# Gathered attention on Trainium2: one semaphore for each gather, early small groups of scales, later statistics

## The chip, the cores and the metric

The kernel runs on one core of a Trainium2 chip. The metric is the device time of one execution in microseconds (us); the kernel before took 2165.13 us in the median of three executions (2162.35 to 2165.2). Times of single instructions come from one further execution that the hardware profiler recorded.

## The reference

Eight stages follow each other on the same activations, 128 sequences of 64 tokens with 128 channels, which makes 64 tiles of 128 tokens (two sequences each): attention L0a, mixture L0f, attention L1a, L1f, L2a, the routed SwiGLU mixture L2f, attention L3a, and the mixture of attentions L3f. The change concerns only the stage that joins the end of L2f with L3a:

```python
x = x + w_routed * y[place]             # L2f: each token fetches its expert's row
xhat = layernorm(x)                     # over the 128 channels
s = xhat @ ctx.T * scale + mask         # L3a: one head, within a sequence of 64
o = softmax(s) @ ctx                    # keys and values are the same context
x = x + (layernorm(o) * gamma + beta)
# L3f begins with the mean and variance of this new x
```

## The kernel before

Each stage is a block in which every engine has its own list of instructions, written out by loops over an index i. Instructions of different engines are ordered by semaphores alone; between stages stands a barrier of all engines at which the semaphores are cleared. There is no planner: the order on an engine is the order of the text.

`gather_attention` (from L1937) is a software pipeline over the 64 tiles. `at(i, lag)` gives the tile u = i - lag if there is one; so in pass i an engine works on the tile i - lag of each of its parts. `group_at(i, lag, size)` gives the first tile of a group at the pass u + lag. Rings have four slots (`RING` = 4), PSUM tiles two.

- **SP** issues the loads, in order: the mask of eight tiles at lag 2 (256 KB, L1999, one buffer), the keys `kT` of one tile at lag 8 (64 KB, L2003), and the values `v` at lag 12 (64 KB, L2006). Keys wait until the scores of the tile four before are done, values until PV of the tile four before is done, the mask until the last mask was used.
- **POOL** issues one indirect DMA per tile that gathers the routed rows (L2017), 24 passes ahead; then adds beta to four tiles at lag 16 (L2023), and multiplies four normalised outputs by gamma and adds them to x at lag 43 (L2029, L2033).
- **PE** has in each pass the transpose of probabilities (lag 16, L2042), the scores (lag 14: mask, L2050, then keys, L2054), PV (lag 18, L2063) and the transpose of xhat (lag 12, L2069).
- **ACT** has the exponentials (15), copies (13, 17, 19), xhat (lag 11, L2093) and three of four normalised outputs (lag 39, L2099).
- **DVE** adds up the tile (lag 0, L2122) and takes its statistics (L2148), takes statistics of the output (lag 20, L2136), reduces the scores (lag 14, L2161), makes the mask (lag 11, L2174), normalises each fourth output (lag 39, L2180) and takes statistics of the new x (lag 44, L2184). Between these stand the steps of `RootScales` (L1885 to L1932): 17 or 18 small instructions, spread over three passes, that make mean and inverse root for a group: 8 tiles of x (lag 8), 16 of the output (lag 36), 16 of the new x (lag 60). The scales of the new x are what the next stage reads.

The gathers share two semaphores, one for the even and one for the odd groups of eight: DVE's wait for one tile of a group is a wait for all eight.

Of the kernel before, what the change touches and what calls it, by code (L numbers as in the profile page):

```python
# [17 lines left out]
P = 128  # L18
# [1850 lines left out]
class RootScales:  # L1869

    def __init__(self, name, sems, stats, tmp, rstd, nmr, made, factor, eps, den=None):
        self.stats, self.rstd, self.nmr, self.made, self.factor, self.eps, self.den = (stats, rstd, nmr, made, factor,
                                                                                       eps, den)
        self.mean, self.diff, self.var, self.root, self.den_eps = (tmp[:, j, :] for j in range(5))
        self.step = sems(name + "_step")
        self.head = 3 if den is None else 4
        self.turn = self.head + 13

    def behind(self, dve, n, k):
        wait(dve, self.step, self.turn * n + self.head + k)  # L1880

    def moments(self, dve, u, n):
        mean_e, m2_e, mean_o, m2_o = (self.stats(u)[:, :, j] for j in (1, 2, 4, 5))
# [4 lines left out]
        if self.den is not None:  # L1888
            den = self.den(u)
# [3 lines left out]
    def between(self, dve, n):  # L1893
# [4 lines left out]
    def total(self, dve, n):  # L1898
# [3 lines left out]
    def variance(self, dve, n):  # L1902
# [7 lines left out]
    def seed(self, dve, n):  # L1910
# [4 lines left out]
    def squared(self, dve, n, k):  # L1915
# [4 lines left out]
    def scaled(self, dve, n, k):  # L1920
# [3 lines left out]
    def refined(self, dve, u, n, k):  # L1924
        self.behind(dve, n, 6 + 3 * k)
        out = self.root if k < 2 else self.rstd(u)
# [3 lines left out]
    def shift(self, dve, u, n):  # L1930
        self.behind(dve, n, 13)
        dve.scalar_tensor_tensor(out=self.nmr(u), in0=self.mean, scalar=-0.5, in1=self.rstd(u), op0=ALU.mult,  # L1932
# [3 lines left out]
def gather_attention(c, name, sems, r, ctx_dram, ctxT, mask, gamma, beta, scale):  # L1936
# [3 lines left out]
    LAST, AHEAD = 20, 24  # L1940
    with ExitStack() as octx:
        o_all = octx.enter_context(nc.sbuf_tensor(name + "_o_all", [P, NT, P + 1], F32))
        with ExitStack() as ctx:
# [8 lines left out]
            xs, tmp = sb("x_stats", [P, GR, 6]), sb("x_tmp", [P, 5, GR])  # L1952
# [8 lines left out]
            gathered = [sem(f"gathered{q}") for q in range(2)]  # L1961
# [7 lines left out]
            x_new, x_new_stats, new_scales = sem("x_new"), sem("x_new_stats"), sem("new_scales")  # L1969
            groups = lambda v, size: lambda u: v[:, u:u + size]  # L1970
            of_x = RootScales(name + "_x", sems, lambda u: xs, tmp, groups(c.rstd, GR), groups(c.nmr, GR), scales_made,
                              1.0 / (P * scale * scale), EPS / (scale * scale))
            of_new = RootScales(name + "_new", sems, lambda u: c.stats[:, u:u + GO, :], new_tmp, groups(c.rstd, GO),
                                groups(c.nmr, GO), new_scales, 1.0 / P, EPS)
            of_o = RootScales(name + "_o", sems, lambda u: os, o_tmp, groups(o_rstd, GO), groups(o_nmr, GO), o_scales,
                              1.0 / P, EPS, lambda u: o_all[:, u:u + GO, P])
# [18 lines left out]
            def _(sp):  # L1995
                for i in range(NT + LAST):
# [7 lines left out]
                    for u, s in at(i, 12):  # L2004
# [5 lines left out]
            def _(pool):  # L2010
                pool.memset(v[:, :, :, P:P + 1], 1.0).then_inc(ones_made, 1)
                for i in range(-AHEAD, NT + 44):
                    for t, q in at(i, -AHEAD):
                        n = t // GR
                        if t % GR == 0 and n >= 2:
                            pool.wait_ge(gathered[n % 2], 16 * GR * (n // 2))
                        pool.indirect_dma_start(r.xhat[:, t, :], None, r.sorted_y,  # L2017
                                                bass.IndirectOffsetOnAxis(ap=r.place[:, t:t + 1], axis=0)
                                                ).then_inc(gathered[n % 2], 16)
# [5 lines left out]
                    for u, n in four_at(i, 43):  # L2025
# [46 lines left out]
            def _(act):  # L2072
                for i in range(NT + 40):
# [16 lines left out]
                    for u, s in at(i, 11):  # L2090
                        wait(act, scales_made, u // GR + 1)
# [3 lines left out]
                    for u, s in at(i, 39):  # L2095
                        if u % GT == GT - 1:
                            continue
                        wait(act, o_scales, u // GO + 1)
# [4 lines left out]
            def _(dve):  # L2103
                for i in range(NT + 47):
                    for u, n in group_at(i, 8):
                        wait(dve, x_stats, u + GR)
                        of_x.moments(dve, u, n)
                    for u, n in group_at(i, 36, GO):
                        wait(dve, o_stats, u + GO)
                        of_o.moments(dve, u, n)  # L2110
                    for u, n in group_at(i, 60, GO):
                        wait(dve, x_new_stats, u + GO)
                        of_new.moments(dve, u, n)
                    for which, lag, size in ((of_x, 9, GR), (of_o, 37, GO), (of_new, 61, GO)):
                        for u, n in group_at(i, lag, size):
                            which.squared(dve, n, 0)
                    for which, lag, size in ((of_x, 10, GR), (of_o, 38, GO), (of_new, 62, GO)):
                        for u, n in group_at(i, lag, size):
                            which.refined(dve, u, n, 1)
                    for u, s in at(i, 0):  # L2120
                        wait(dve, gathered[u // GR % 2], 16 * GR * (u // GR // 2 + 1))
# [3 lines left out]
                    for which, lag, size in ((of_x, 8, GR), (of_o, 36, GO), (of_new, 60, GO)):  # L2125
                        for u, n in group_at(i, lag, size):
                            which.between(dve, n)
                    for which, lag, size in ((of_x, 9, GR), (of_o, 37, GO), (of_new, 61, GO)):
                        for u, n in group_at(i, lag, size):
                            which.scaled(dve, n, 0)  # L2130
                    for which, lag, size in ((of_x, 10, GR), (of_o, 38, GO), (of_new, 62, GO)):
                        for u, n in group_at(i, lag, size):
                            which.squared(dve, n, 2)
# [3 lines left out]
                    for which, lag, size in ((of_x, 8, GR), (of_o, 36, GO), (of_new, 60, GO)):  # L2137
                        for u, n in group_at(i, lag, size):
                            which.total(dve, n)
                    for which, lag, size in ((of_x, 9, GR), (of_o, 37, GO), (of_new, 61, GO)):  # L2140
                        for u, n in group_at(i, lag, size):
                            which.refined(dve, u, n, 0)
                    for which, lag, size in ((of_x, 10, GR), (of_o, 38, GO), (of_new, 62, GO)):
                        for u, n in group_at(i, lag, size):
                            which.scaled(dve, n, 2)
                    for u, s in at(i, 0):
                        wait(dve, x_summed, u + 1)
                        dve.bn_stats(xs[:, u % GR, :], c.x[:, u, :]).then_inc(x_stats, 1)  # L2148
                    for which, lag, size in ((of_x, 8, GR), (of_o, 36, GO), (of_new, 60, GO)):
                        for u, n in group_at(i, lag, size):  # L2150
                            which.variance(dve, n)
                    for which, lag, size in ((of_x, 9, GR), (of_o, 37, GO), (of_new, 61, GO)):
                        for u, n in group_at(i, lag, size):
                            which.squared(dve, n, 1)
                    for which, lag, size in ((of_x, 10, GR), (of_o, 38, GO), (of_new, 62, GO)):
                        for u, n in group_at(i, lag, size):
                            which.refined(dve, u, n, 2)
# [5 lines left out]
                    for which, lag, size in ((of_x, 8, GR), (of_o, 36, GO), (of_new, 60, GO)):  # L2163
                        for u, n in group_at(i, lag, size):
                            which.seed(dve, n)
                    for which, lag, size in ((of_x, 9, GR), (of_o, 37, GO), (of_new, 61, GO)):
                        for u, n in group_at(i, lag, size):
                            which.scaled(dve, n, 1)
                    for which, lag, size in ((of_x, 10, GR), (of_o, 38, GO), (of_new, 62, GO)):
                        for u, n in group_at(i, lag, size):  # L2170
                            which.shift(dve, u, n)
                    for u, n in group_at(i, 11):
# [3 lines left out]
                    for u, s in at(i, 39):  # L2176
                        if u % GT < GT - 1:
                            continue
                        wait(dve, o_scales, u // GO + 1)
# [463 lines left out]
```

## Time and profile before

| what | value |
| --- | --- |
| median of three executions | 2165.13 us |
| the profiled execution, its own time | 2163.45 us |
| its span, first to last instruction | 2161.7 us |
| mean granted clock of TensorE | 0.922 of full speed |
| busy share of the span: PE, DVE, ACT, POOL | 88%, 76%, 63%, 51% |
| the stage `gather_attention`, about | 1646 to 1836 us |

The busy shares are averages over eight stages. In the page's forty slices the stage is the one stretch in which the granted clock of TensorE is 5 of 10. A wait is idle time of an engine just before an instruction, with what ended it; it costs something only where this engine is what the end of the stage waits for.

### The profile page before, as it was taken

The numbers are of one execution on the slowest core, as the hardware profiler recorded it, in microseconds if no ns is written. First come the engines' busy times: TensorE is split into PE (matmuls) and PEld (weight loads), VectorE is DVE, ScalarE is ACT, GpSimd is POOL, SyncE is SP. The second block draws the span as 40 slices with busy tenths as digits, with TensorE's granted clock in tenths as the row PEclk, the third lists the DMA queues.
The fourth block names the chain that finished last, engine by engine and source line by source line (L and its number), as shares of the span: only waits on it lengthen the run. The fifth ranks groups of instructions, "written<-read, shape, count | busy, mean of one in ns | idle before, by whom it ended". The sixth has DMA issues, their size and how long they took to land. (4 is left out here: it accounts for less than half of the span.)

```text
span 2161.7 us, 87133 instructions
## 1 busy us (share of the span) xinstructions
PE 1907.0 (88%) x32111; PEld 1451.2 (67%) x32111; DVE 1634.0 (76%) x3631; ACT 1364.7 (63%) x3729; POOL 1102.9 (51%) x1286
## 2 busy tenths in 40 slices
PE   4999987989999979999989995999993973799998
PEld 3777754757777758888866663787772431677776
DVE  5888877866777768888856667677663786599998
ACT  3777766656555546666545554567772753599997
POOL 4666632862333315555557772755775754233332
PEclk9999986999999989999999997999996555799999
DMA  4211112000000011000001110113442520000000
GB/s 118 50 48 48 48 36 56 4 7 18 13 15 13 13 54 58 0 0 0 0 23 34 33 30 14 49 60 101 143 144 73 146 71 21 2 17 15 15 15 21
DMA packets 174358, 87.98 MB, mean 41 GB/s; under 512 B 70892, under 2 KB 168840, under 8 KB 174216
## 3 DMA queue, kind: packets, MB, share of 16 engines
q1 hardware_dynamic: 161576, 62.31, 10.7%
q0 software_dynamic: 7296, 21.38, 3.3%
q10 hardware_dynamic: 5344, 2.43, 0.5%
q8 instruction: 84, 1.38, 0.3%
q14 instruction: 58, 0.48, 0.1%
HBM read 66.13 MB, written 19.93 MB: 40 GB/s over the span
## 5 line engine op out<-in xcount | busy, mean ns | idle before, releaser
L1453 POOL TENSOR_TENSOR L1f_hl<-L1f_h,L1f_hh 128x512 fp32r<-128x512 f32 x128 | 167.2, 1307 | 126.1 <-DVE L1f_hh L1465 125.8
L1414 ACT ACTIVATE L1f_h<-L1f_H,L1f_w_b 128x512 f32<-128x512 f32 x192 | 131.9, 687 | 104.0 <-PE L1f_H L884 98.0
L383 POOL TENSOR_TENSOR L1a_wide<-L1a_flat,head_of_row 128x512 f32<-128x512 f32 x64 | 66.6, 1040 | 200.0 <-ACT L1a_flat L579 157.5
L383 POOL TENSOR_TENSOR L3f_wide<-L3f_flat,head_of_row 128x512 f32<-128x512 f32 x64 | 66.7, 1042 | 190.1 <-PE L3f_S L451 167.6
L1465 DVE CAST L1f_hh<-L1f_h 128x512 fp32r<-128x512 f32 x192 | 128.1, 674 | 31.5 <-ACT L1f_h L1414 30.4
L605 DVE TENSOR_REDUCE L1a_mx<-L1a_S 128x16 f32<-128x1024 f32 x64 | 78.4, 1225 | 80.2 <-PE L1a_S L451 80.2
L1800 ACT ACTIVATE L2f_both_act<-L2f_both_A 128x512 f32<-128x512 f32 x114 | 68.2, 598 | 93.0 <-PE L2f_both_G L884 92.2
L1831 DVE TENSOR_TENSOR L2f_both_h<-L2f_both_G,L2f_both_act 128x512 f32<-128x512 f32 x114 | 78.2, 686 | 63.8 <-ACT L2f_both_act L1800 63.3
L383 POOL TENSOR_TENSOR L0a_wide<-L0a_flat,head_of_row 128x512 f32<-128x512 f32 x64 | 66.5, 1040 | 85.2 <-ACT L0a_xhat L592 77.6
L605 DVE TENSOR_REDUCE L0a_mx<-L0a_S 128x16 f32<-128x1024 f32 x64 | 78.4, 1225 | 39.1 <-PE L0a_S L451 39.1
L1737 POOL TENSOR_TENSOR L2f_both_hl<-L2f_both_h,L2f_both_hh 128x512 fp32r<-128x512 f32 x66 | 85.5, 1296 | 31.4 <-ACT L2f_both_hh L1805 26.7
L1260 ACT ACTIVATE L0f_parts<-L0f_psA,L0f_w_logits 128x128 f32<-128x128 f32 x256 | 73.0, 368 | 38.5 <-PE L0f_psA L1319 38.5
L718 POOL TENSOR_TENSOR L2a_wide<-L2a_flat,head_of_row 128x512 f32<-128x512 f32 x64 | 66.5, 1040 | 45.6 <-ACT L2a_still L810 34.0
L830 DVE COPY_PREDICATED L2a_weights<-L2a_mask_raw,L2a_S 128x1024 f32<-128x1024 int32 x64 | 85.7, 1339 | 3.7 <-PE L2a_S L746 3.7
L605 DVE TENSOR_REDUCE L3f_mx<-L3f_S 128x16 f32<-128x1024 f32 x64 | 78.4, 1224 | 11.3 <-PE L3f_S L451 7.4
L1303 DVE SCALAR_TENSOR_TENSOR x_all<-L0f_psD,L0f_w_logits,x_all 128x128 f32<-128x128 f32 x256 | 69.1, 344 | 20.8 <-PE L0f_psD L1319 20.8
L1718 POOL DMA_INDIRECT sorted_x<-L2f_w_xhat_all,L2f_w_place x64 | 69.4, 1084 | 24.5 <-issue 19.2
L620 DVE TENSOR_TENSOR L1a_less_max<-L1a_S,L1a_mx 128x1024 f32<-128x1024 f32 x64 | 78.4, 1225 | 4.5
L620 DVE TENSOR_TENSOR L0a_less_max<-L0a_S,L0a_mx 128x1024 f32<-128x1024 f32 x64 | 78.4, 1224 | 4.5
L402 PE MATMUL L0a_PT<-ident,L0a_less_max 128*128 128x128 f32 x512 | 77.0, 273 | 1.4 <-ACT L0a_probs_T L558 1.4
L402 PE MATMUL L1a_PT<-ident,L1a_less_max 128*128 128x128 f32 x512 | 76.9, 273 | 1.4 <-ACT L1a_probs_T L558 1.4
L620 DVE TENSOR_TENSOR L3f_less_max<-L3f_S,L3f_mx 128x1024 f32<-128x1024 f32 x64 | 77.9, 1217 | 0.1
(520 smaller groups left out, 6804.2 us busy)
## 6 DMA issues: line engine op xcount, KB each, us to landing
L0a_mask_raw<-mask SPq DMA_DIRECT2D x256, 32.0 KB
sorted_x<-L1f_zero SPq DMA_DIRECT2D x4, 1408.0 KB, 12.3
L2f_both_xhat<-sorted_x SPq DMA_DIRECT2D x22, 256.0 KB, 3.8
sorted_y<-L2f_both_y_out SPq DMA_DIRECT2D x22, 256.0 KB, 4.0
L0a_ctxT<-ctx_T SPq DMA_DIRECT2D x64, 64.0 KB
L1a_ctxT<-ctx_T SPq DMA_DIRECT2D x64, 64.0 KB
L1a_mask_raw<-mask SPq DMA_DIRECT2D x256, 0.1 KB
L2a_ctxT<-ctx_T SPq DMA_DIRECT2D x64, 64.0 KB
```

What stands on the lines that cost most here:

```text
L383: pool.tensor_tensor(wide[:, s], flat[:, s, :].rearrange("p (b n) -> p b n", b=B2).unsqueeze(2).broadcast_to([P, B2, 4, S]), c.head_of_row ...
L402: mm = pe.transpose(psPT[:, P * gj:P * gj + P], less[:, s % 2, h:h + 2, :].rearrange("p h k -> p (h k)"), c.ident[:, :])
L605: dve.tensor_reduce(mx[:, s, :].rearrange("p (g j) -> p g j", j=4), S4, AX.X, ALU.max).then_inc(max_made, 1)
L620: dve.tensor_tensor(less[:, s % 2].rearrange("p (g j) k -> p g j k", j=4), S4, mx4.unsqueeze(3).broadcast_to([P, 4, 4, S]), ALU.subtract). ...
L830: dve.copy_predicated(W[:, s].rearrange("p (g j) n -> p g j n", j=4), M_raw[:, s, :].unsqueeze(1).unsqueeze(1).broadcast_to([P, 4, 4, S]), ...
L1260: last = act.activation(parts[:, t % 4, j, :], psA[:, t % 2, j, :], ACT.Copy, scale=c.logits[:, t, HALF + j:HALF + j + 1])
L1414: act.activation(h[:, q % 3, :], psH[:, q % 2, :], ACT.Relu, bias=b1[:, q:q + 1]).then_inc(h_kept, 1)
L1453: pool.tensor_tensor(hl[:, q % 3, :], h[:, q % 3, :], hh[:, q % 3, :], ALU.subtract).then_inc(hl_pool, 1)
L1465: dve.tensor_copy(hh[:, q % 3, :], h[:, q % 3, :]).then_inc(hh_made, 1)
L1718: pool.indirect_dma_start(r.sorted_x, bass.IndirectOffsetOnAxis(ap=r.place[:, t:t + 1], axis=0), r.xhat[:, t, :], None).then_inc(scattered ...
L1737: pool.tensor_tensor(hl[:, p, :], h[:, p, :], hh[:, p, :], ALU.subtract).then_inc(hl_made, 1)
L1831: dve.tensor_tensor(h[:, q, :], psG[:, z, :], act_sb[:, q, :], ALU.mult).then_inc(h_made, 1)
```

## The change

Gathers get eight semaphores in turn, so that a tile waits for its own; POOL waits before a gather for the one eight before. Scales of x come in groups of 4, 4, 8, 8 and so on, and those of the output and of the new x in groups of 16, 16, 16, 8, 8; the statistics' ring for x has 16 places. The steps of a group start in the pass behind its last tile (`sized_at`). For all parts of the pipeline with lags of 11 to 20, `at` gives tiles 0 to 7 four passes earlier, then nothing for four passes, then tile 8 in its old pass. Values are loaded at lag 9 in place of 12, the mask is made at lag 6 in place of 11; keys stay at lag 8. The statistics of the new x, and with them its scales, come eight passes later (lag 52). For the last 16 tiles the addition to x moves from POOL to DVE (lag 44, four instructions on 128x512). `RootScales` only learns the size of a group; its instructions are the same.

```diff
+    X_SIZES, O_SIZES = (4, 4) + (8,) * (NT // 8 - 1), (16,) * (NT // 16 - 1) + (8, 8)
+    EARLY, HOLD, LATE, NORM = 4, 8, 16, 10
-    LAST, AHEAD = 20, 24
+    LAST, AHEAD, FETCHES = 20, 24, 8
...
-            xs, tmp = sb("x_stats", [P, GR, 6]), sb("x_tmp", [P, 5, GR])
+            xs, tmp = sb("x_stats", [P, GO, 6]), sb("x_tmp", [P, 5, GO])
...
-            gathered = [sem(f"gathered{q}") for q in range(2)]
+            gathered = [sem(f"gathered{q}") for q in range(FETCHES)]
...
             def at(i, lag):
-                if 0 <= i - lag < NT:
-                    yield i - lag, (i - lag) % RING
+                u = i - lag
+                if NORM < lag <= LAST and u < 2 * EARLY:
+                    u = u + EARLY if u < EARLY else NT
+                if 0 <= u < NT:
+                    yield u, u % RING
...
+            def sized_at(i, lag, sizes):
+
+                u = 0
+                for n, size in enumerate(sizes):
+                    if i == u + size - 1 + lag:
+                        yield u, size, n
+                    u += size
+
+            def group_of(t, sizes):
+                return next(n for n, u in enumerate(itertools.accumulate(sizes)) if t < u)
...
-                    for u, s in at(i, 12):
+                    for u, s in at(i, 9):
                         wait(sp, o_done, u - 3)
                         sp.dma_start(v[:, s, :, 0:P], ctx_dram[u * P:(u + 1) * P, :].rearrange("(b t) d -> t b d", b=B2)
...
-                        n = t // GR
-                        if t % GR == 0 and n >= 2:
-                            pool.wait_ge(gathered[n % 2], 16 * GR * (n // 2))
+                        if t >= FETCHES:
+                            pool.wait_ge(gathered[t % FETCHES], 16 * (t // FETCHES))
                         pool.indirect_dma_start(r.xhat[:, t, :], None, r.sorted_y,
                                                 bass.IndirectOffsetOnAxis(ap=r.place[:, t:t + 1], axis=0)
-                                                ).then_inc(gathered[n % 2], 16)
+                                                ).then_inc(gathered[t % FETCHES], 16)
...
-                        pool.wait_ge(o_scaled, n + 1)
-                        pool.wait_ge(x_based, n + 1)
-                        pool.tensor_tensor(x4, x4, o4, ALU.add).then_inc(x_new, 1)
+                        if u < NT - LATE:
+                            pool.wait_ge(o_scaled, n + 1)
+                            pool.wait_ge(x_based, n + 1)
+                            pool.tensor_tensor(x4, x4, o4, ALU.add).then_inc(x_new, 1)
...
-                for i in range(NT + 47):
-                    for u, n in group_at(i, 8):
-                        wait(dve, x_stats, u + GR)
-                        of_x.moments(dve, u, n)
-                    for u, n in group_at(i, 36, GO):
-                        wait(dve, o_stats, u + GO)
-                        of_o.moments(dve, u, n)
-                    for u, n in group_at(i, 60, GO):
-                        wait(dve, x_new_stats, u + GO)
-                        of_new.moments(dve, u, n)
+                for i in range(NT + 48 + HOLD):
+                    for u, size, n in sized_at(i, 1, X_SIZES):
+                        wait(dve, x_stats, u + size)
+                        of_x.moments(dve, u, size, n)
+                    for u, size, n in sized_at(i, 21, O_SIZES):
+                        wait(dve, o_stats, u + size)
+                        of_o.moments(dve, u, size, n)
+                    for u, size, n in sized_at(i, 45 + HOLD, O_SIZES):
+                        wait(dve, x_new_stats, u + size)
+                        of_new.moments(dve, u, size, n)
...
-                        wait(dve, gathered[u // GR % 2], 16 * GR * (u // GR // 2 + 1))
+                        wait(dve, gathered[u % FETCHES], 16 * (u // FETCHES + 1))
...
-                    for u, n in group_at(i, 11):
+                    for u, n in group_at(i, 6):
                         wait(dve, m_loaded, 16 * (n + 1))
...
-                    for u, s in at(i, 44):
-                        wait(dve, x_new, u // GT + 1)
+                    for u, n in four_at(i, 44):
+                        if u >= NT - LATE:
+                            x4 = c.x[:, u:u + GT, :]
+                            wait(dve, o_scaled, n + 1)
+                            wait(dve, x_based, n + 1)
+                            dve.tensor_tensor(x4, x4, o_all[:, u:u + GT, 0:P], ALU.add).then_inc(x_new_late, 1)
+                    for u, s in at(i, 44 + HOLD):
+                        if u >= NT - LATE:
+                            wait(dve, x_new_late, (u - NT + LATE) // GT + 1)
+                        wait(dve, x_new, min(u, NT - LATE - 1) // GT + 1)
                         dve.bn_stats(c.stats[:, u, :], c.x[:, u, :]).then_inc(x_new_stats, 1)
```

## Rows read from the trace of the kernel before

**Rows 1.** Stretches: bounds, length, busy PE, PEld, DVE, ACT, POOL (x count), clock, DMA share, GB/s.

```profile
1646.10:1836.00 189.90, 111.31 (x768) 57.37 (x768) 130.28 (x620) 95.29 (x369) 120.14 (x113) 0.50 0.29 79
1680.00:1700.00 20.00, 18.95 (x133) 9.79 (x133) 14.74 (x77) 14.61 (x58) 15.55 (x17) 0.50 0.51 137
1740.00:1760.00 20.00, 17.37 (x120) 9.04 (x121) 20.00 (x94) 15.27 (x63) 10.19 (x9) 0.50 0.27 74
```

**Rows 2.** Waits, 1640 to 1836: us in total, times, longest.

```profile
DVE x_all L2122 <- DMA L2f_w_xhat_all<-sorted_y,L2f_w_place: 25.7, 3, 17.4
...
DVE ln_stats L2184 <- POOL x_all L2033: 21.8, 6, 11.2
```

**Rows 3.** POOL in order of time: start, us, line, out<-in, count, [idle before].

```profile
1647.09 0.96 POOL L2017 DMA_INDIRECT L2f_w_xhat_all<-sorted_y,L2f_w_place  x1 [0.59 <-issue]
...
1655.88 0.94 POOL L2017 DMA_INDIRECT L2f_w_xhat_all<-sorted_y,L2f_w_place  x1 [0.30 <-issue]
...
1698.39 1.28 POOL L2023 TENSOR_TENSOR x_all<-x_all,L3a_w_beta 128x512 f32<-128x512 f32 x1
...
1735.52 1.20 POOL L2029 TENSOR_TENSOR L3a_o_all<-L3a_o_all,L3a_w_gamma 128x512 f32<-128x512 f32 x1
1736.79 1.17 POOL L2033 TENSOR_TENSOR x_all<-x_all,L3a_o_all 128x512 f32<-128x512 f32 x1
```

**Rows 4.** DVE in order of time: tiles 0, 8, 16, 22, 44; new statistics.

```profile
1658.43 0.35 DVE L2122 SCALAR_TENSOR_TENSOR x_all<-L2f_w_xhat_all,L2f_w_w_routed,x_all 128x128 f32<-128x128 f32 x1 [17.38 <-DMA L2f_w_xhat_all<-sorted_y,L2f_w_place]
...
1668.61 0.35 DVE L2122 SCALAR_TENSOR_TENSOR x_all<-L2f_w_xhat_all,L2f_w_w_routed,x_all 128x128 f32<-128x128 f32 x1 [5.06 <-DMA L2f_w_xhat_all<-sorted_y,L2f_w_place]
...
1679.21 0.35 DVE L2122 SCALAR_TENSOR_TENSOR x_all<-L2f_w_xhat_all,L2f_w_w_routed,x_all 128x128 f32<-128x128 f32 x1 [3.28 <-DMA L2f_w_xhat_all<-sorted_y,L2f_w_place]
...
1687.21 0.34 DVE L2122 SCALAR_TENSOR_TENSOR x_all<-L2f_w_xhat_all,L2f_w_w_routed,x_all 128x128 f32<-128x128 f32 x1
...
1725.97 0.34 DVE L2122 SCALAR_TENSOR_TENSOR x_all<-L2f_w_xhat_all,L2f_w_w_routed,x_all 128x128 f32<-128x128 f32 x1
...
1738.00 0.29 DVE L2184 BATCH_NORM_STATS2 ln_stats<-x_all 128x6 f32<-128x128 f32 x1 [11.17 <-POOL x_all L2033]
```

**Rows 5.** PE in order of time: scores and PV of one step, scores of the next.

```profile
1689.90 0.26 PE L2050 MATMUL L3a_S<-L3a_mask_bias,ident_bf 128*64 128x64 bf16 x2
...
1690.37 0.69 PE L2063 MATMUL L3a_O<-L3a_ctx,L3a_probs_T 64*64 64x129 f32 x4
...
1691.61 0.26 PE L2050 MATMUL L3a_S<-L3a_mask_bias,ident_bf 128*64 128x64 bf16 x2
```

**Rows 6.** SP's queue in order of time: values, then keys of another tile.

```profile
1701.83 0.61 SPq L2006 DMA_DIRECT2D L3a_ctx<-ctx  x1
1702.48 0.59 SPq L2003 DMA_DIRECT2D L3a_ctxT<-ctx_T  x1
```

**Rows 7.** DMA issues: count, KB each, us from issue to landing.

```profile
L2f_both_xhat<-sorted_x SPq DMA_DIRECT2D x22, 256.0 KB, 3.8
...
L1a_w_q<-L_xattn_Wq SPq DMA_DIRECT2D x1, 64.0 KB, 2.3
L1a_w_k<-L_xattn_Wk SPq DMA_DIRECT2D x1, 64.0 KB, 2.1
```

**Rows 8.** DVE in order of time while POOL works without a break.

```profile
1742.69 1.29 DVE L2122 SCALAR_TENSOR_TENSOR x_all<-L2f_w_xhat_all,L2f_w_w_routed,x_all 128x128 f32<-128x128 f32 x1
1743.91 1.22 DVE L1895 SCALAR_TENSOR_TENSOR L3a_x_tmp<-L3a_x_tmp 128x8 f32<-128x8 f32 x1
```

**Rows 9.** DVE in order of time: last reduction of scores, tile 47 normalised, last scale.

```profile
1800.04 0.22 DVE L2161 TENSOR_REDUCE L3a_less_max<-L3a_S 128x1 f32<-128x64 f32 x1
...
1811.13 0.34 DVE L2180 TENSOR_SCALAR L3a_o_all<-L3a_o_all,L3a_o_rstd,L3a_o_nmr 128x128 f32<-128x128 f32 x1
...
1833.87 0.17 DVE L1932 SCALAR_TENSOR_TENSOR ln_neg_mean_rstd<-L3a_new_tmp,ln_rstd 128x16 f32<-128x16 f32 x1
```

**Rows 10.** Page, group of instructions: busy us, mean ns | idle before.

```profile
L1831 DVE TENSOR_TENSOR L2f_both_h<-L2f_both_G,L2f_both_act 128x512 f32<-128x512 f32 x114 | 78.2, 686 | 63.8 <-ACT L2f_both_act L1800 63.3
```

More of the change, by code:

```diff
@@ L1873, in __init__ @@
                                                                                        eps, den)
-        self.mean, self.diff, self.var, self.root, self.den_eps = (tmp[:, j, :] for j in range(5))
+        self.tmp = tmp
         self.step = sems(name + "_step")
@@ L1877, in __init__, with of_size, moments @@
         self.turn = self.head + 13
+    def of_size(self, size):
+        self.mean, self.diff, self.var, self.root, self.den_eps = (self.tmp[:, j, 0:size] for j in range(5))
     def behind(self, dve, n, k):
         wait(dve, self.step, self.turn * n + self.head + k)
-    def moments(self, dve, u, n):
-        mean_e, m2_e, mean_o, m2_o = (self.stats(u)[:, :, j] for j in (1, 2, 4, 5))
+    def moments(self, dve, u, size, n):
+        self.of_size(size)
+        mean_e, m2_e, mean_o, m2_o = (self.stats(u, size)[:, :, j] for j in (1, 2, 4, 5))
         wait(dve, self.made, n)
@@ L2090, in _ @@
                     for u, s in at(i, 11):
[L2091 removed]
+                        wait(act, scales_made, group_of(u, X_SIZES) + 1)
                         wait(act, xT_done, u - 3)
@@ L2143, in _ @@
-                    for which, lag, size in ((of_x, 10, GR), (of_o, 38, GO), (of_new, 62, GO)):
-                        for u, n in group_at(i, lag, size):
-                            which.scaled(dve, n, 2)
+                    for which, lag, sizes in ((of_x, 1, X_SIZES), (of_o, 21, O_SIZES),
+                                              (of_new, 45 + HOLD, O_SIZES)):
+                        for u, size, n in sized_at(i, lag, sizes):
+                            which.total(dve, u, size, n)
@@ new lines, in _ @@
+                    for which, lag, sizes in ((of_x, 2, X_SIZES), (of_o, 22, O_SIZES),
+                                              (of_new, 46 + HOLD, O_SIZES)):
+                        for u, size, n in sized_at(i, lag, sizes):
+                            which.refined(dve, u, size, n, 0)
+                    for which, lag, sizes in ((of_x, 3, X_SIZES), (of_o, 23, O_SIZES),
+                                              (of_new, 47 + HOLD, O_SIZES)):
+                        for u, size, n in sized_at(i, lag, sizes):
+                            which.scaled(dve, u, size, n, 2)
@@ L2155, in _ @@
-                    for which, lag, size in ((of_x, 10, GR), (of_o, 38, GO), (of_new, 62, GO)):
-                        for u, n in group_at(i, lag, size):
-                            which.refined(dve, u, n, 2)
+                        dve.bn_stats(xs[:, u % GO, :], c.x[:, u, :]).then_inc(x_stats, 1)
+                    for which, lag, sizes in ((of_x, 1, X_SIZES), (of_o, 21, O_SIZES),
+                                              (of_new, 45 + HOLD, O_SIZES)):
+                        for u, size, n in sized_at(i, lag, sizes):
+                            which.variance(dve, u, size, n)
@@ new lines, in _ @@
+                    for which, lag, sizes in ((of_x, 2, X_SIZES), (of_o, 22, O_SIZES),
+                                              (of_new, 46 + HOLD, O_SIZES)):
+                        for u, size, n in sized_at(i, lag, sizes):
+                            which.squared(dve, u, size, n, 1)
+                    for which, lag, sizes in ((of_x, 3, X_SIZES), (of_o, 23, O_SIZES),
+                                              (of_new, 47 + HOLD, O_SIZES)):
+                        for u, size, n in sized_at(i, lag, sizes):
+                            which.refined(dve, u, size, n, 2)
```

119 lines of the change are left out of this document (62 added, 57 removed).

## The prediction

> **What bounds the kernel now.** I read the table of stretches first. The stage that the diff touches, from the first gather's set-up to the last new scale, lasts 189.9 us and no engine is busy through it: PE 111, DVE 130, ACT 95, POOL 120 [rows 1]. So it is a chain of waits, and the list of waits says which: DVE waited 25.7 us in three goes for gathered rows and 21.8 us in six for POOL's new x [rows 2]. TensorE's granted clock is 0.50 through the whole stage, its 1.2 GHz level, after an idle stretch before; in the fullest 20 us it was busy for 18.95 and the clock still did not rise [rows 1]. I take the clock as unchanged.
>
> Then I followed each queue in order of time. A "step" below is one pass of the loop index i; in step i DVE adds up tile i, reduces the scores of tile i-14, and so on.
>
> *POOL.* Gather 0 is issued at 1647.09 and gather 7 at 1655.88, so 1.256 us each. The additions of beta begin at 1698.39, behind gather 40. All 64 gathers and the seventh addition of beta come ahead of the first product with gamma (1735.52) and the first addition of new x (1736.79) [rows 3]. POOL waits for nothing on this way.
>
> *DVE.* It adds up tile 0 at 1658.43, when the eighth gather has landed (2.55 us after its issue), stops again for the second and third eight (5.06 and 3.28 us), and is at step 22 at 1687.21 and at step 44 at 1725.97: (1725.97 - 1687.21) / 22 = 1.76 us a step. At the end of step 44 it wants the statistics of new tile 0, which POOL has not made, and stands for 11.17 us until 1738.00 [rows 4].
>
> *PE.* The scores of two neighbouring tiles start at 1689.90 and 1691.61, so a step cannot be under 1.71 us there; from the start of scores to the end of PV in the same step are 1690.37 + 0.69 - 1689.90 = 1.16 us [rows 5].
>
> **The change part by part.**
>
> *Semaphore per gather, small first groups.* Gather u is issued at 1647.1 + 1.256u and lands 2.6 us later; tile 0 is added up at 1649.7 in place of 1658.4. The first scales need four tiles: they are made in step 6, near 1658.4, when before only tile 0 was being added up. From there each step is paced by its gather (1.256 us); steps that hold the scales of a group are hardly longer (steps 16 to 22 had three of them and took (1687.21 - 1679.21) / 6 = 1.33 each [rows 4]). With a landing of 2.9 us, since transfers of keys now run beside it, step 28 is at 1647.1 + 28 x 1.256 + 2.9 = 1685.2; I write 1686. Before, step 28 is at 1687.2 + 6 x 1.76 = 1697.8, so 12 us are gained here. The hole of four steps behind tile 7 costs nothing more: those steps run at the gathers' pace anyway. POOL's wait before each gather is for one issued eight before, 10 us old: nothing; if each cost a hand-over by semaphore, 0.04 us (POOL's sum ends at 1736.79 + 1.17, DVE goes on at 1738.00 [rows 3, 4]), 56 of them would move POOL's end by 2.2 us.
>
> *Values loaded three steps earlier (lag 12 to 9), keys unmoved (lag 8).* This is the part to watch. SP's queue is in order. Keys of tile u+2 now stand right behind the values of tile u, and these wait for PV of tile u-4, which PE does in step u+14. The keys are wanted in step u+16. Before they were issued four steps ahead of their use; now two. From scores to scores two steps on there are: 1.16 us to the end of PV [rows 5], 0.05 for SP's hand-over, 0.65 from one issue of SP to the next [rows 6], the landing L, and another 0.05: 1.91 + L. For L the nearest rows are weight loads of the same 64 KB on the same queue, 2.1 and 2.3 us [rows 7]; I take 2.1, the one of the two that also stands right behind another load. That is 4.0 us for two steps, 2.0 for one: slower than 1.76. Bounds: at or below L = 1.5 nothing changes; the row of 256 KB gives 3.8 [rows 7], 2.85 us a step.
>
> *Mask made in step 6 of its eight in place of 11.* Its 256 KB are issued behind the values too, at PE's step u+6, in which DVE already wants them: DVE stands for up to 3.8 us [rows 7], but scores are reduced two steps ahead of the turn of the probabilities, so I count only 1.2 us per eight steps, for this and for the keys behind the mask together (0 to 3). That is 0.15 a step.
>
> *New statistics eight steps later.* Step 52 is reached at 1686 + 24 x 2.15 = 1737.6. POOL's order up to its first new x is unchanged, so DVE goes on at 1738.0 as before, but from step 52 and not 44: the 11.17 us stall is gone, eight steps won, half of them already lent to the slower steps.
>
> *POOL's heap.* Between then and step 54 POOL has seven operations of some 1.2 us that it did during steps 45 to 52 before. While POOL works, a DVE instruction on two tensors of SBUF takes 1.29 us where it takes 0.34 without [rows 4, 8], and one of only eight columns still 1.22 [rows 8]; steps 53 and 54 hold ten such instructions of the scales of o. I add 4 us to these steps (0 if they slip between, 6 if each waits): steps 53 to 55 end at 1738 + 3 x 2.0 + 4 = 1748. What is left of the scores, 22 steps to the last tile, has one mask: 22 x 2.0 + 1.2 = 45.2, so 1793.2 against 1800.04 [rows 9].
>
> *Smaller last groups, four additions moved from POOL to DVE.* Before, 11.1 us from the last reduction to the normalising of tile 47, then 22.9 to the last scale [rows 9]. After: the scales of 56 to 63 run interleaved with a set of new ones and free of the wait for new x, but under four POOL operations: 10.2. Then POOL must do the product and sum of tiles 44 to 47 and the product of 48 to 51, 0.5 + 3 x 1.22 = 4.2, before DVE's first addition. A turn is now product 1.2 + 0.5 latency + addition 0.69 (the nearest row, 128x512 with one side in PSUM [rows 10]) + two statistics 0.4 = 2.8, against 1.2 + 1.2 + 0.5 + 0.4 = 3.3 with the sum on POOL. The last addition ends at 15.5, since 17 instructions of new scales stand in its way; four statistics 0.8, and two sets of scales, of 48 to 55 and of 56 to 63, at 3.5 each with eight statistics 1.6: 24.4. In sum 34.6 in place of 34.0: the tail is no gain (3 either way).
>
> *The sum.* 1793.2 + 34.6 = 1827.8 against 1834.0: 6.2 us less. The profiled execution took 2163.45 us (its span 2161.7), 1.7 under the median of the three timed, 2165.13. So 2157.2 for it and 2158.9 for a median: I forecast **2159**. Its own range is 2155 to 2163 (L between 2.0 and 2.3).
>
> **The rivals.**
>
> *The keys are not late.* If L is 1.5 to 1.8, the step stays near 1.76, DVE waits for POOL until 1738 in step 52, steps 53 to 55 end at 1747, 22 steps of 1.83 end at 1787.3, and the tail gives 1822: 12 us, **2153**. For it: 2.55 us is what a gather takes with POOL's own handling in it, and loads of keys were never seen to be waited for. Against: both rows of 64 KB are over 2.
>
> *DVE takes it back.* The heap costs its full 6, each later set of scales meets POOL again, and the tail takes 37: 1.5 us left, **2164**, within what can be told from no change. For it: DVE was busy for all 20.0 us of 1740 to 1760 [rows 1]. Against: DVE waits now for scores in most steps, and a wait is where the lock costs nothing. The Trainium skill, SBUF — State Buffer, section "Who interferes with whom", says that an instruction of VectorE with two SBUF inputs and a GpSimd one that reads SBUF exclude each other for the whole instruction, the later one blocked fully. By that rule each of the ten instructions pays a whole POOL operation, which is this rival's full 6 in place of my 4; the trace agrees in kind.
>
> *Slower: keys behind values.* One mechanism, at SP: from L = 2.7 on the step is 2.3, and 46 steps from 1686 with 7 for the heap and the masks end at 1799, no gain; at L = 3.3 the step is 2.6, the scores end at 1812 and the stage at 1847: **2178**. For it: gathers, values and masks share the DMA engines, and the row of 256 KB is 3.8. Against: the DMA share of the fullest 20 us was about half.
>
> That the change doesn't do what it says is part of the second: the first statistics would be early and the end the same.
>
> **How the numbers follow.** Forecast 0.46, keys not late 0.26, DVE takes it back 0.17, slower 0.11. About 0.2%, 4.3 us, can be told from no change: 2160.8 to 2169.5. The forecast's range lies for about two thirds below 2160.8 (0.31), the first rival wholly (0.25): faster 0.56. The rest of the forecast, the second rival and the mild end of the third make 0.34, and 0.10 is slower. The range of 8 in 10 goes from 2150 to 2169: under it lies the far half of the first rival, over it the strong form of the third.
>
> **What would show it.** Right: DVE's first addition near 1650 and step 28 near 1686; waits of PE's scores for ctxT, steps of 2.0 between 1690 and 1735; no 11 us gap, or one under 2 us, ahead of the new statistics; blocked instructions of the scales of o just behind 1738; a tail of 34 us. Wrong: steps of 1.7 and a wait of 10 us for new x (first rival); POOL's first new x later than 1739, which would move everything behind it; a granted clock above 0.50 in the stage.

## The result, and the profile after

The changed kernel takes 2175.88 us (median of 8, 2175.17 to 2179.72); the kernel before, on the same chip, 2165.13 (8, 2162.09 to 2167.41). The ratio is 1.0057 [1.0046, 1.0068]: **slower by 0.6%**, where 2159 was forecast and 2150 to 2169 given. The profiled execution took 2179.01 us, 3.1 over its median, and it comes to the stage 4 us later than that of before, by code that is the same in both: most of this arises in the router of L2f, at 1315 to 1334 us, where the granted clock of TensorE averages 0.81 in place of 1.00. So start times are not compared here but the length of the stage: from the start of DVE's last copy of L2f to the end of the last new scale. Before, that copy starts at

```profile
1640.36 0.69 DVE L1855 COPY L2f_both_y_out<-L2f_both_O 128x512 f32<-128x512 f32 x1 [1.45 <-PE L2f_both_O L1788]
```

and the last scale ends at 1833.87 + 0.17 [rows 9]: 193.7 us. DVE of the changed kernel, in order of time (copy; tiles 0 and 28; reduction of tile 16; a mask; reduction of tile 32; tile 52; first new statistics; last reduction; tile 47 normalised; last scale):

```profile
1644.48 0.69 DVE L1855 COPY L2f_both_y_out<-L2f_both_O 128x512 f32<-128x512 f32 x1 [1.43 <-PE L2f_both_O L1788]
...
1654.38 0.35 DVE L2155 SCALAR_TENSOR_TENSOR x_all<-L2f_w_xhat_all,L2f_w_w_routed,x_all 128x128 f32<-128x128 f32 x1 [9.21 <-DMA L2f_w_xhat_all<-sorted_y,L2f_w_place]
...
1690.61 0.34 DVE L2155 SCALAR_TENSOR_TENSOR x_all<-L2f_w_xhat_all,L2f_w_w_routed,x_all 128x128 f32<-128x128 f32 x1
...
1698.06 0.22 DVE L2203 TENSOR_REDUCE L3a_less_max<-L3a_S 128x1 f32<-128x64 f32 x1 [2.18 <-PE L3a_S L2085]
...
1703.20 1.13 DVE L2219 TENSOR_SCALAR L3a_mask_bias<-L3a_mask_raw 128x512 bf16<-128x512 int32 x1 [4.92 <-DMA L3a_mask_raw<-mask]
...
1737.27 0.23 DVE L2203 TENSOR_REDUCE L3a_less_max<-L3a_S 128x1 f32<-128x64 f32 x1 [1.82 <-PE L3a_S L2085]
...
1753.72 1.40 DVE L2155 SCALAR_TENSOR_TENSOR x_all<-L2f_w_xhat_all,L2f_w_w_routed,x_all 128x128 f32<-128x128 f32 x1
1755.90 0.28 DVE L2237 BATCH_NORM_STATS2 ln_stats<-x_all 128x6 f32<-128x128 f32 x1
...
1815.95 0.23 DVE L2203 TENSOR_REDUCE L3a_less_max<-L3a_S 128x1 f32<-128x64 f32 x1
...
1826.33 0.34 DVE L2225 TENSOR_SCALAR L3a_o_all<-L3a_o_all,L3a_o_rstd,L3a_o_nmr 128x128 f32<-128x128 f32 x1
...
1850.27 0.17 DVE L1945 SCALAR_TENSOR_TENSOR ln_neg_mean_rstd<-L3a_new_tmp,ln_rstd 128x8 f32<-128x8 f32 x1
```

The stage is 1850.44 - 1644.48 = 206.0 us, 12.3 longer (the medians differ by 10.7). Up to step 28 it is ahead, as forecast: 46.1 us after the copy, before 57.4 (step 28 at 1697.80). Then it loses: step 52 is at 1753.72, (1753.72 - 1690.61) / 24 = 2.63 us a step. The wait of 11.17 us ahead of the new statistics [rows 4] is gone, because DVE comes 13.7 us after POOL's first new x (1741.02 + 1.17):

```profile
1741.02 1.17 POOL L2064 TENSOR_TENSOR x_all<-x_all,L3a_o_all 128x512 f32<-128x512 f32 x1
```

The waits of the stage (1639 to 1851; us in total, times, longest) and its stretches (columns of [rows 1]):

```profile
DVE L3a_mask_bias L2219 <- DMA L3a_mask_raw<-mask: 24.0, 6, 4.9
PE L3a_S L2081 <- DMA L3a_ctxT<-ctx_T: 21.1, 18, 2.7
...
DVE x_all L2155 <- DMA L2f_w_xhat_all<-sorted_y,L2f_w_place: 13.3, 6, 9.2
```

```profile
1650.20:1852.40 202.20, 114.01 (x768) 58.69 (x768) 135.72 (x676) 96.94 (x369) 115.56 (x110) 0.50 0.27 74
1700.00:1720.00 20.00, 13.38 (x90) 6.63 (x86) 12.96 (x68) 9.94 (x42) 16.39 (x17) 0.50 0.41 111
```

The 47.5 us of waits of [rows 2] fell to 13.3, and 45.1 us of two new kinds took their place. PE, which was busy for 18.95 of 20 us [rows 1], is so for 13.38. The granted clock is 0.50, the 1.2 GHz level, in both. SP's queue and PE at one such place show both waits at once:

```profile
1698.69 0.61 SPq L2037 DMA_DIRECT2D L3a_ctx<-ctx  x1
1699.34 0.60 SPq L2030 DMA_DIRECT2D L3a_mask_raw<-mask  x1
1699.98 0.59 SPq L2034 DMA_DIRECT2D L3a_ctxT<-ctx_T  x1
```

```profile
1697.95 0.69 PE L2094 MATMUL L3a_O<-L3a_ctx,L3a_probs_T 64*64 64x129 f32 x4
...
1703.64 0.27 PE L2081 MATMUL L3a_S<-L3a_mask_bias,ident_bf 128*64 128x64 bf16 x2 [2.67 <-DMA L3a_ctxT<-ctx_T]
```

PV ends at 1698.64 and lets the values go, the mask behind them is issued 0.65 later, the keys 0.64 after that. DVE has the mask at 1703.20, 3.86 us after its issue and 4.56 after PV; PE has the keys at 1703.64.

### The profile page after: what moved, and what is told of

The parts are those of the page before. It is cut to its first block and busy times, and to the rows that moved or that the text cites. A ratio compares the mean times of both kernels' runs of the same rounds, so it can differ in the third digit from the quotient of the medians.

```text
span 2176.9 us, 87204 instructions
## 1 busy us (share of the span) xinstructions
PE 1913.7 (88%) x32111; PEld 1456.4 (67%) x32111; DVE 1639.4 (75%) x3687; ACT 1366.6 (63%) x3729; POOL 1097.5 (50%) x1282
## 3 DMA queue, kind: packets, MB, share of 16 engines
q1 hardware_dynamic: 161576, 62.31, 10.7%
## 5 line engine op out<-in xcount | busy, mean ns | idle before, releaser
L1718 POOL DMA_INDIRECT sorted_x<-L2f_w_xhat_all,L2f_w_place x64 | 69.5, 1086 | 24.5 <-issue 19.2
## 6 DMA issues: line engine op xcount, KB each, us to landing
sorted_x<-L1f_zero SPq DMA_DIRECT2D x4, 1408.0 KB, 12.3
```

The lines of the kernel that those rows point to most:

```text
L1718: pool.indirect_dma_start(r.sorted_x, bass.IndirectOffsetOnAxis(ap=r.place[:, t:t + 1], axis=0), r.xhat[:, t, :], None).then_inc(scattered ...
```

## The experiments

All medians stand beside runs of the kernel before on the same chip; "stage" is the length defined above, in the one profiled execution.

| kernel | median us | ratio to before [95%] | stage us |
| --- | --- | --- | --- |
| changed kernel | 2175.88 | 1.0057 [1.0046, 1.0068] | 206.0 |
| 1 keys earlier | 2167.58 | 1.0020 [1.0011, 1.0029] | 198.2 |
| 2 mask earlier | 2169.53 | 1.0029 [1.0018, 1.0040] | 199.7 |
| 3 both | 2152.00 | 0.9948 [0.9934, 0.9961] | 183.0 |
| 4 before, values alone | 2185.44 | 1.0104 [1.0089, 1.0120] | 213.4 |
| 5 values back | 2154.01 | 0.9955 [0.9941, 0.9968] | 184.6 |
| 6 as 3, hold 16 | 2153.72 | 0.9947 [0.9933, 0.9961] | 182.2 |
| 7 as 3, end undone | 2145.97 | 0.9920 [0.9907, 0.9934] | 176.5 |
| 8 as 3, first groups undone | 2152.78 | 0.9945 [0.9932, 0.9959] | 182.8 |
| 9 as 3, sums on POOL | 2151.19 | 0.9934 [0.9920, 0.9948] | 180.8 |
| 10 as 3, groups of 16 | 2150.46 | 0.9933 [0.9919, 0.9947] | 178.4 |
| 11 fetch and hold alone | 2147.53 | 0.9917 [0.9903, 0.9931] | 176.4 |
| 12 fetch alone | 2163.66 | 0.9994 [0.9985, 1.0003] | 193.6 |

**1. Keys earlier** (SP's loop).

```diff
-                    for u, s in at(i, 8):
+                    for u, s in at(i, 5):
```

> The changed kernel with the loads of keys three steps earlier on SP, so that keys of tile u+4 and not of u+2 stand behind the values of tile u, as they did in the kernel before. Theory M (the mask is late: its load stands behind values that wait for PE's step u+6, the step in which DVE wants it): the waits of DVE for the mask stay at 4 to 5 us, five of them, the waits of PE's scores for ctxT go, and the time stays near the changed kernel's: 2170 to 2176 us. Theory K (keys behind values are what costs): the steps between two masks go from 2.06 to 1.76 us, 46 of them, and the time falls by 12 us or more, to 2164 or less. Theory P (neither; DVE and GpSimd hold each other up): within 2 us of the changed kernel, with no wait for ctxT left.

Measured 2167.58: 8 us won on the changed kernel, between M (2170 to 2176) and K (2164 or less). PE waits for no keys any more; DVE's waits for the mask stay (waits of the stage; then the reductions of tiles 16 and 32):

```profile
DVE L3a_mask_bias L2219 <- DMA L3a_mask_raw<-mask: 23.6, 6, 4.7
```

```profile
1693.74 0.23 DVE L2203 TENSOR_REDUCE L3a_less_max<-L3a_S 128x1 f32<-128x64 f32 x1 [0.83 <-PE L3a_S L2085]
...
1731.53 0.20 DVE L2203 TENSOR_REDUCE L3a_less_max<-L3a_S 128x1 f32<-128x64 f32 x1
```

Sixteen tiles take 37.8 us, with both waits 39.2 (1737.27 - 1698.06).

**2. Mask earlier.**

```diff
-                for i in range(NT + LAST):
-                    for u, n in group_at(i, 2):
+                for i in range(-2, NT + LAST):
+                    for u, n in group_at(i, -2):
```

> The changed kernel with the load of each mask four steps earlier on SP; keys stay behind the values. Theory M: DVE's waits for the mask (4.3 to 4.9 us, five behind step 22) go, the scores keep a pace of about 2.0 us a step, and step 52 comes near the time at which GpSimd's first new x is there anyway: 2156 to 2163 us. Theory K: the mask's wait was only where the keys' wait showed, the pace stays at 2.5 us a step or more, 2169 to 2175 us. Theory P: within 3 us of the changed kernel.

Measured 2169.53: 6 us won, K's range and not M's. DVE waits for no mask, and PE more for keys: waits, reductions of tiles 16 and 32, and one stretch of SP and PE:

```profile
PE L3a_S L2081 <- DMA L3a_ctxT<-ctx_T: 31.1, 25, 2.8
```

```profile
1699.27 0.23 DVE L2203 TENSOR_REDUCE L3a_less_max<-L3a_S 128x1 f32<-128x64 f32 x1 [1.96 <-PE L3a_S L2085]
...
1737.34 0.23 DVE L2203 TENSOR_REDUCE L3a_less_max<-L3a_S 128x1 f32<-128x64 f32 x1 [2.19 <-PE L3a_S L2085]
```

```profile
1709.24 0.60 SPq L2030 DMA_DIRECT2D L3a_mask_raw<-mask  x1
1709.88 0.58 SPq L2034 DMA_DIRECT2D L3a_ctxT<-ctx_T  x1
...
1719.37 0.59 SPq L2034 DMA_DIRECT2D L3a_ctxT<-ctx_T  x1
```

```profile
1713.04 0.26 PE L2081 MATMUL L3a_S<-L3a_mask_bias,ident_bf 128*64 128x64 bf16 x2 [1.82 <-DMA L3a_ctxT<-ctx_T]
...
1719.23 0.27 PE L2081 MATMUL L3a_S<-L3a_mask_bias,ident_bf 128*64 128x64 bf16 x2
...
1721.82 0.27 PE L2081 MATMUL L3a_S<-L3a_mask_bias,ident_bf 128*64 128x64 bf16 x2 [0.81 <-DMA L3a_ctxT<-ctx_T]
...
1723.53 0.27 PE L2081 MATMUL L3a_S<-L3a_mask_bias,ident_bf 128*64 128x64 bf16 x2
...
1725.99 0.27 PE L2081 MATMUL L3a_S<-L3a_mask_bias,ident_bf 128*64 128x64 bf16 x2 [0.69 <-DMA L3a_ctxT<-ctx_T]
```

Sixteen tiles take 38.1 us. Keys issued at 1719.37 are used at 1721.82: 2.45, so L = 2.40 without the hand-over, and two steps take 1723.53 - 1719.23 = 4.30, what 1.91 + 2.40 says. This place is a little slow: over the eighteen waits of this run for keys behind values the middle one of the same reading is 2.36, so L about 2.3, and the next two steps take 1725.99 - 1721.82 = 4.17. Behind a mask it is 1713.04 - 1709.88 = 3.16.

**3. Both edits**, the two diffs above together.

> Both edits: keys three steps earlier and masks four steps earlier. Theories M and K alike: no wait of DVE for the mask and none of PE for ctxT, a pace of 1.75 us a step as in the kernel before, and DVE meets GpSimd's first new x in step 52 with a wait of some us: 2150 to 2158 us, better than both kernels. Theory P: the other parts of the change cost more than they give, 2166 us or more.

Measured 2152.00, in M's and K's range; P falls. The two waits are gone; reductions of tiles 16 and 32, and the first new statistics:

```profile
1689.01 0.23 DVE L2203 TENSOR_REDUCE L3a_less_max<-L3a_S 128x1 f32<-128x64 f32 x1 [0.51 <-PE L3a_S L2085]
...
1716.35 0.23 DVE L2203 TENSOR_REDUCE L3a_less_max<-L3a_S 128x1 f32<-128x64 f32 x1 [0.82 <-PE L3a_S L2085]
...
1737.50 0.29 DVE L2237 BATCH_NORM_STATS2 ln_stats<-x_all 128x6 f32<-128x128 f32 x1 [9.87 <-POOL x_all L2064]
```

27.3 us for sixteen tiles, 1.71 each. So **neither theory was right alone**: keys late alone cost 10.7 us in sixteen tiles, the mask late alone 10.5, both together 11.9. They lie beside each other: while DVE stands for the mask, the keys land (the fence of SP and PE of the changed kernel: the mask at 1703.20, the keys at 1703.64). Each edit by itself only uncovers the other wait: 8 and 6 us apart, 24 together.

**4. The disputed edit alone, on the kernel before** (SP's values; nothing else).

```diff
-                    for u, s in at(i, 12):
+                    for u, s in at(i, 9):
```

> The kernel before with one edit of the change alone: the values three steps earlier (lag 9 in place of 12), the mask still made in step 11 of its eight. Theory M: no wait for the mask over 1 us; the pace goes from 1.76 to 2.0 us a step, which the wait for new x hides up to step 44, and the 33 steps behind it cost about 8 us: 2171 to 2175 us. Theory K: a pace of 2.5 us, 25 us more, 2185 us or over. Theory P: 2163 to 2168 us, as before.

Measured 2185.44, 1.0% slower: K's figures. PE's scores wait 32.9 us in 29 goes for keys, DVE never for the mask (made in step 11 there). Reductions of tiles 16 and 32:

```profile
1711.75 0.22 DVE L2161 TENSOR_REDUCE L3a_less_max<-L3a_S 128x1 f32<-128x64 f32 x1 [1.89 <-PE L3a_S L2054]
...
1750.92 0.22 DVE L2161 TENSOR_REDUCE L3a_less_max<-L3a_S 128x1 f32<-128x64 f32 x1 [2.50 <-PE L3a_S L2054]
```

39.2 us again, as in the changed kernel: the single number 9 is enough for this pace, here by the keys alone.

**5. The changed kernel with the values back.**

```diff
-                    for u, s in at(i, 9):
+                    for u, s in at(i, 12):
```

> The changed kernel with one edit of the change undone: the values again at lag 12. Theory V (the values alone make both waits, since keys and masks queue behind them): the keys are again issued four steps ahead and the mask three steps (5 us at 1.7 us a step, against 3.4 us of landing), both waits go, and the time is that of the kernel with keys and masks moved up, 2150 to 2155 us. Theory W (the mask asked for in step 6 in place of 11 is late for itself, whatever the values do): the masks' waits of DVE stay at 2 us or more and the time is 2160 us or over.

Measured 2154.01: V. DVE's waits for the mask are 1.0 us in all. The stage is 1.6 longer than in 3; keys are waited for three times at the start (8.1 us).

**6. As 3, the new statistics sixteen steps later.**

```diff
-    EARLY, HOLD, LATE, NORM = 4, 8, 16, 10
+    EARLY, HOLD, LATE, NORM = 4, 16, 16, 10
```

> The kernel with keys and masks moved up, and the new statistics sixteen steps later in place of eight. Theory G (DVE has caught up with GpSimd: its wait of 11 us in step 52 is what is left over, and GpSimd's additions after it are not the bound): DVE comes to step 60 without a wait, 8 of the 11 us are won in the scores, some of it given back in the tail: 2142 to 2149 us. Theory H (GpSimd's products and sums, 2.4 us for four tiles, bound the rest from 1736 us on): the time stays within 2 us of 2152.

Measured 2153.72: H's figure, but not its mechanism. POOL does not bound the rest: from 1752 on it waits for DVE's normalised tiles (1.18 us ahead of the product at 1752.43, 1.90 at 1758.04). As G has it, the last reduction comes earlier, 1784.69 - 1641.19 = 143.5 us after the copy where kernel 3 takes 148.5; but the tail is 38.7 us in place of 34.5 and gives 4.2 of the 5.0 back. No more than 5 is won: the wait of 9.87 us is gone, but DVE then does the scales of a group of x under POOL's unbroken run of products and sums, instructions on eight columns:

```profile
1737.95 1.14 DVE L1901 SCALAR_TENSOR_TENSOR L3a_x_tmp<-L3a_x_tmp 128x8 f32<-128x8 f32 x1
...
1739.22 1.09 DVE L1907 TENSOR_TENSOR L3a_x_tmp<-L3a_x_tmp 128x8 f32<-128x8 f32 x1
...
1748.77 0.17 DVE L1939 SCALAR_TENSOR_TENSOR L3a_x_tmp<-L3a_x_tmp 128x8 f32<-128x8 f32 x1
```

Some 1.1 us each, 0.17 where it slips between; one (L1891, from 1734.60) takes 3.08, over two instructions of POOL in a row. The Trainium skill, SBUF — State Buffer, section "Who interferes with whom", has the later one of the two wait out the whole instruction of the other; the trace agrees: the price is that of POOL's instruction (1.2), not of DVE's.

**7. As 3, with the end undone.**

```diff
-    X_SIZES, O_SIZES = (4, 4) + (8,) * (NT // 8 - 1), (16,) * (NT // 16 - 1) + (8, 8)
-    EARLY, HOLD, LATE, NORM = 4, 8, 16, 10
+    X_SIZES, O_SIZES = (4, 4) + (8,) * (NT // 8 - 1), (16,) * (NT // 16)
+    EARLY, HOLD, LATE, NORM = 4, 8, 0, 10
```

> The kernel with keys and masks moved up, and the end of the change undone: last groups of sixteen again, and the last four additions of new x on GpSimd. By the prediction's step on the tail (34.6 us in place of 34.0) the time stays within 3 us of 2152. A rival: the smaller groups are worth the turn that they save, 4 of 0.5 us and a set of scales less at the end, and the time rises by 4 us or more.

Measured 2145.97: 6 us less than 3, outside both expectations: undoing the end neither costs nothing nor costs time, it wins. **9** has only the second of these edits (`LATE` 0: sums on POOL), **10** only the first (groups of sixteen).

> The kernel with keys and masks moved up, with the last four additions of new x back on GpSimd; the two small last groups stay. Theory D (additions on DVE cost: GpSimd's product of four tiles is 1.5 us late behind each, since DVE normalises the next tile only after its addition, 2.69 us a turn against 2.40 with both on GpSimd): 2145 to 2149 us. Theory S (the small last groups cost, one more set of scales among the last reductions): 2150 to 2154 us.

> The kernel with keys and masks moved up, with the last groups of sixteen again; the last four additions of new x stay on DVE. Theory D: 2150 to 2154 us. Theory S: 2145 to 2149 us.

Measured 2151.19, S's range, and 2150.46, D's: the two contradict each other, so neither is right alone. By the stage the edits give 2.1 and 4.6 us, both together 6.4; the intervals of the ratios of 9 and 10 overlap each other's and that of 3, so that the times by themselves show only both together. POOL's last products in kernel 3, then in 7:

```profile
1801.46 1.18 POOL L2059 TENSOR_TENSOR L3a_o_all<-L3a_o_all,L3a_w_gamma 128x512 f32<-128x512 f32 x1
1804.15 1.17 POOL L2059 TENSOR_TENSOR L3a_o_all<-L3a_o_all,L3a_w_gamma 128x512 f32<-128x512 f32 x1 [1.51 <-DVE L3a_o_all L2225]
```

```profile
1799.89 1.18 POOL L2059 TENSOR_TENSOR L3a_o_all<-L3a_o_all,L3a_w_gamma 128x512 f32<-128x512 f32 x1
1801.15 1.18 POOL L2064 TENSOR_TENSOR x_all<-x_all,L3a_o_all 128x512 f32<-128x512 f32 x1
1802.28 1.22 POOL L2059 TENSOR_TENSOR L3a_o_all<-L3a_o_all,L3a_w_gamma 128x512 f32<-128x512 f32 x1
```

With the sum on DVE a turn is 2.69 us, since DVE normalises the next tile only behind its own sum; with both on POOL 2.39. Small groups add sets of 17 or 18 instructions, whatever their width.

**8. As 3, with the small first groups undone.**

```diff
-    X_SIZES, O_SIZES = (4, 4) + (8,) * (NT // 8 - 1), (16,) * (NT // 16 - 1) + (8, 8)
-    EARLY, HOLD, LATE, NORM = 4, 8, 16, 10
+    X_SIZES, O_SIZES = (8,) * (NT // 8), (16,) * (NT // 16 - 1) + (8, 8)
+    EARLY, HOLD, LATE, NORM = 0, 8, 16, 10
```

> The kernel with keys and masks moved up, and the small first groups undone: groups of eight from the start and nothing four steps early; the semaphore for each gather stays. Theory G: DVE waits 11 us for GpSimd in step 52 anyway, so that four steps less at the start, some 7 us, come out of that wait: within 1.5 us of 2152, with a wait of 4 to 6 us in step 52. A rival: the start is on the path and the time rises by 4 us or more.

Measured 2152.78, as G: no difference to 3. The wait for new x is 5.8 us in place of 9.9.

**11 and 12. Two parts of the change, and one, alone**: the changed kernel with

```diff
-    X_SIZES, O_SIZES = (4, 4) + (8,) * (NT // 8 - 1), (16,) * (NT // 16 - 1) + (8, 8)
-    EARLY, HOLD, LATE, NORM = 4, 8, 16, 10
+    X_SIZES, O_SIZES = (8,) * (NT // 8), (16,) * (NT // 16)
+    EARLY, HOLD, LATE, NORM = 0, 8, 0, 10
...
-                    for u, s in at(i, 9):
+                    for u, s in at(i, 12):
...
-                    for u, n in group_at(i, 6):
+                    for u, n in group_at(i, 11):
```

and in 12 with `HOLD` 0.

> Of the whole change only the semaphore for each gather and the new statistics eight steps later; values, mask, first groups and the end are as in the kernel before. Theory G (the two parts that count are these: sums early, and the scores not held at step 44): 2145 to 2150 us. A rival: the four steps won at the start and the earlier values do count, 2152 us or more.

> Of the whole change only the semaphore for each gather. Theory G: DVE comes to step 44 earlier and waits there for GpSimd's first new x (1736 to 1738 us) as before, only longer, 18 us or more: 2161 to 2167 us. A rival: the earlier start is worth something of its own, 2157 us or less.

Measured 2147.53 and 2163.66, both G. With 0.9917 kernel 11 is as good as 7 (0.9920): two parts of the change by themselves beat the kernel before by 0.8%, and the whole by 1.3%. In 12 the first new statistics show where an early start alone goes:

```profile
1738.04 0.29 DVE L2237 BATCH_NORM_STATS2 ln_stats<-x_all 128x6 f32<-128x128 f32 x1 [18.56 <-POOL x_all L2064]
```

**The ledger**, by stages: 193.7 before; semaphores -0.1 (12); new statistics later -17.1 (11); small first groups +0.1 (8 to 3); the end +6.4 (7 to 3); values earlier, with keys and masks behind them, +23.0 (3 to changed; 21.4 from 5). The sum is +12.3, what was measured. It rests on one execution of each, and on this order of the steps; the medians go the same way in its three large terms. The later statistics without the semaphores were not run, so how much of the 17.1 us they give by themselves is not shown.

## Why the prediction was wrong, step by step

- *Semaphore per gather, small first groups.* Right in place: tile 0 at 1654.38 and step 28 at 1690.61, less 4.1 for the later start 1650.3 and 1686.5, against 1649.7 and 1686. That these steps are worth nothing without the later statistics (12), and the four early steps nothing in kernel 3 (8), where they come out of the wait for new x, it did not see.
- *Values three steps earlier*: the place and the chain were right, the size a little too small. L is 2.3 to 2.4, not 2.1, at the upper end of its own range; two steps 4.2 to 4.3, not 4.0.
- *The failed step: "I count only 1.2 us per eight steps (0 to 3), for this and for the keys behind the mask together."* DVE stood 4.3 to 4.9 us at each of the last five masks, and with the mask alone late (1) eight steps cost 18.9 - 13.7 = 5.2 us: waits of 4.50 and 3.27 us, and masks that DVE then makes under POOL's additions of beta, 1.92 and 1.82 us where kernel 3 takes 0.42. The reason given, that scores are reduced two steps ahead, holds nothing back: DVE's list is in order, the next reduction stands behind the mask, and PE and ACT stop for it. The price was to be had from the rows: 0.05 + 0.65 [rows 6] + 3.8 [rows 7] = 4.5 us from PV to the mask, and PV is in the step in which DVE wants it; measured 4.56. Keys alone are not cheap either: 19.0 in eight steps (2). PE's scores of every second tile start there at 1717.52, 1721.82, 1725.99, 1731.64 and 1736.76: 4.30 and 4.17 for two steps, then 5.65 for the pair whose keys stand behind the mask on SP's queue, and 5.12 for the next.
- And the terms were added (2.0 + 0.15 a step). These waits overlap, and both together cost little more than one: 39.2 / 2 = 19.6 us in eight steps, where the sum has 17.2. From step 28 to 52, 2.63 us a step were measured for 2.15, and 24 x 0.48 = 11.5 us put step 52 behind POOL's first new x. Not all of this is keys and masks (see POOL's heap).
- *New statistics later.* The stall did go, and POOL was where it was to be (1742.19 - 4.1 = 1738.1). Kernel 3, with no wait for keys or masks, is the first rival, "keys not late", forecast at 2153: 2152.
- *POOL's heap*: 10 us for steps 53 to 55 from 1738; in 3, where DVE meets it, those three pitches are 6.0, 3.0 and 1.5 us. In the changed kernel DVE meets POOL's run before step 52, in steps 46 to 52, which take 19.2 us for a forecast of 12.9. Two of six lengthened instructions:

```profile
1742.40 1.29 DVE L2225 TENSOR_SCALAR L3a_o_all<-L3a_o_all,L3a_o_rstd,L3a_o_nmr 128x128 f32<-128x128 f32 x1
...
1746.34 1.22 DVE L1901 SCALAR_TENSOR_TENSOR L3a_x_tmp<-L3a_x_tmp 128x8 f32<-128x8 f32 x1
```

What the six take over their usual lengths adds up to some 5 us, an estimate: that much of the 11.5 is POOL's.
- *Behind step 52* the last reduction took 62.2 us (1815.95 - 1753.72) for 55.6 forecast. The masks of steps 54 and 62 held DVE for 4.33 and 4.42 us; the sum had one of them, at 1.2.
- *The tail*, 34.6: measured 1850.44 - 1815.95 = 34.5, which is luck: the right sum of wrong parts. (The forecast's own parts behind 10.2 add up to 24.9, not 24.4: 15.5 + 0.8 + 2 x 3.5 + 1.6.) Later statistics shorten it (11: 1821.71 - 1792.42 = 29.3, before 34.0), and the edits of the end give that back.
- The rival that went this way, "keys behind values", had the place, the pace (2.6) and nearly the time (2178), but partly by luck: its L of 3.3 is seen only behind a mask or in the pair after one (3.16 to PE's use; issued at 1733.49 and used at 1736.76 in run 2), and it counts 46 steps from step 28 where the last reduction, in step 77, is 49 steps on. DVE's wait for the mask, the failed step, was not in its chain, only within 7 us for heap and masks.

## What to carry to other kernels

On a queue that issues in order, a load is as late as the wait of the load in front of it: when one load is moved, work out for every other one on that queue which event now releases it and how many steps that is ahead of its use. Waits of different engines in one ring are not added: each is priced as if it were alone, the larger one is nearly the whole (here 10.7 and 10.5 us alone, 11.9 together), and curing one shows only what the next allows. An early start is worth what the next fixed date leaves of it; here POOL's first new x was that date, and moving DVE's question for it gave 17 us on top of the earlier fetch, which alone had given none.

## What the runs showed of the hardware

Two things not expected. A load of 64 KB behind another of 64 KB took 2.2 to 3.3 us from its issue to PE's use (run 2, eighteen of them, 2.36 in the middle) and 2.9 to 3.8 behind one of 256 KB (seven, 3.16), while two loads of 64 KB weights had 2.1 and 2.3 [rows 7]. And the code ahead of the stage, the same in all, brought DVE's last copy between 1639.73 (3) and 1645.27 us (11), which is why stages are compared above. The record shows where: in the five runs that come to it after 1643 us (the changed kernel, 2, 5, 8 and 11) the clock granted at 1315 to 1334 us, in the router of L2f, averages 0.79 to 0.84, in the other nine 0.98 to 1.00. Some of PE's transposes run there at the lower level, 1.06 us for four where the kernel before takes 0.60. Why only some executions fall is open.
